# One graph layer on one core: the edge stage in six parts instead of five, with tables, sort operations, loads and bias in another order

## The chip, the core and the metric

The kernel runs on one core of a Trainium2 chip. The metric is the device time of one execution in microseconds (us). The core's engines are TensorE (PE; its weight loads are listed as PEld), VectorE (DVE), ScalarE (ACT), GpSimd (POOL) and SyncE (SP), which issues transfers. Each engine runs its own list of instructions in order and meets the others through semaphores.

## The reference, cut to what matters

```
xn = layernorm(x)                                   # 3125 nodes x 256
h  = xn @ weight_l
agg = segment_sum(edge_weight[:, None] * h[dst], src, 3125)   # 50000 edges
x  = x + agg + bias_l + xn @ weight_r + bias_r + linear_attention(xn) + bo
x  = x + layernorm(z + moe(z)) * gamma + beta,  z = layernorm(x)   # 16 experts, top 2
```

For every edge a row of `h` is fetched by `dst`, scaled, and added to the row `src` of its node. The change touches only this first half, the edge stage.

## The kernel before, in words

The 3125 nodes stand as 25 tiles (buckets) of 128 rows in `m.Y`. The 50000 edges stand as 125 partitions x 400 columns. The columns are cut into parts (`PARTS`); each part is sorted by bucket on the core itself, then its edges are fetched and added.

**Start (L298 to L411, L817 to L855).** SP loads `src`, `dst` and the edge weights and then the nodes in five pieces; ACT's queue loads two tables of constants and the weights. DVE makes the statistics of the nodes and sorts part 0 meanwhile. POOL normalises 25 tiles (L343), adds up three biases, adds them to all nodes in one instruction (L351), and then turns to the fetches. PE transposes and projects each tile; ACT copies `h` out; SP stores it to `h_table`.

**Sorting a part (DVE).** `count_part` compares the buckets and makes a running count, `order_part` turns counts into slots, `slots_of` splits a slot into row (of 128, twice), group of 256 edges and pair, `pair_numbers` and `keep_rows` make the list of pairs. PE's `sum_counts` and `turn_rows` serve them. Then blocks of 10 columns go through `show` (DVE builds one-hots and codes) and `place` (PE adds them up in two banks, 20 matmuls a block). After the last block `read_table` (DVE) decodes the banks: `index` for POOL, `pairs` for ACT. Until `index` of a part is there, POOL can't fetch for it.

**Fetching (POOL, L363).** Two indirect DMAs per group of 256 edges, into a ring of 16 groups. SP waits for each landing, tells PE (`arrived`), and gives a slot of the ring free when the pairs of the group eight back are done.

**Pair steps.** A pair is one group and one bucket: part k has `GROUPS[k] + 24` of them, in all 317. In step J, ACT makes two 128x128 matrices of weights (a square and a ReLU each, L421 and L425, six steps ahead), PE multiplies them with the fetched rows (L584) into one of three banks, and DVE adds the bank to the node tile two steps later (L777). PE's step J waits until the sum of step J-3 is added. Into these steps the work on later parts is laid by step number: in part k, `show` of part k+1 at evenly spread steps, `place` one step later, `read_table(k+1)` at the ninth step from the end, and the sort of part k+2 at steps 4, 9, 14, 20 and 26. From step 48 on, one of 25 attention tiles takes eight steps each (`keys` and `accumulate` on PE, `square` on ACT, L787 and L794 on DVE); `fold_kv` follows, and then 25 mix matmuls, one every second step. In the last part SP also loads the experts' `w1` (16 x 512 KB).

The lines that set the order in the pair steps:

```
add_pair(k, j)                                                  # PE
if j - 1 in shows and place(k + 1, shows[j - 1]): ...
add(kb, J - LATE - J0[kb])                                      # DVE
if j in shows: show(k + 1, shows[j])
if k + 1 < PN and j == PAIRS[k] - 9: read_table(k + 1)
```

## Time and profile before

| | us |
|---|---|
| median of 3 runs | 1121.55 (1119.41 to 1123.85) |
| profiled execution | 1121.06 |
| its span | 1118.8 |
| PE busy | 891.2 |
| ACT busy | 685.3 |
| DVE busy | 610.1 |
| POOL busy | 572.2 |

The span runs from the first to the last instruction. The edge stage takes the first 699 us of it; routing, the experts and the combination follow, and the change doesn't touch them. Busy shares over the whole span mix stages with different limits, so the rows below are taken by stretch. "idle ... <-" names what ended an engine's wait. PEclk is the granted share of TensorE's full clock.

### The profile page before, as it was taken

The page shows a single profiled execution, that of the slowest core. Times are in us where ns is not written, and L with a number is a line of the kernel's source. Part 1 is how long each engine was busy: PE and PEld are TensorE (multiplying, and loading weights), DVE is VectorE, ACT ScalarE, POOL GpSimd, SP SyncE. Part 2 cuts the span into 40 slices and gives each one's busy share as a digit, 9 for nine tenths or more (in the row PEclk, how much of TensorE's full clock was granted, in tenths as well). Part 3 has the DMA queues.
Part 4 walks back from the last instruction along what each step waited for, and adds up shares of the span by engine and source line. Part 5 has one row for each costly group of instructions (what it writes and reads, how often), then busy time and mean ns, then how long its engine had stood idle before and what let it go on. Part 6 is the DMA issues. An engine that isn't in the chain of part 4 may idle for free. (4 is left out here: it accounts for less than half of the span.)

```text
span 1118.8 us, 22140 instructions
## 1 busy us (share of the span) xinstructions
PE 891.2 (80%) x5038; PEld 726.8 (65%) x5039; DVE 610.1 (55%) x1477; ACT 685.3 (61%) x1933; POOL 572.2 (51%) x527
## 2 busy tenths in 40 slices
PE   0954787778967989989889888660599999999795
PEld 0743575556746767767667666550599999999453
DVE  4898877786688756666644333673122222222275
ACT  0627479456946879878799984650355555555342
POOL 0588707872487774777777775177500000000573
PEclk9978799899999999999998999555699999999798
DMA  8432202231223332333333566934122222221353
GB/s 256 146 109 72 86 14 71 77 99 39 62 72 100 100 104 61 101 100 96 97 103 104 163 229 207 313 138 163 53 72 70 70 70 70 70 70 61 91 159 110
DMA packets 75159, 118.84 MB, mean 106 GB/s; under 512 B 12881, under 2 KB 54914, under 8 KB 75074
## 3 DMA queue, kind: packets, MB, share of 16 engines
q0 software_dynamic: 23712, 64.78, 19.2%
q1 hardware_dynamic: 39186, 41.29, 11.2%
q10 hardware_dynamic: 12176, 11.77, 3.3%
q8 instruction: 36, 0.59, 0.2%
q14 instruction: 49, 0.40, 0.1%
HBM read 90.87 MB, written 26.92 MB: 105 GB/s over the span
## 5 line engine op out<-in xcount | busy, mean ns | idle before, releaser
L363 POOL DMA_INDIRECT w_all<-h_table,w_all x394 | 427.0, 1084 | 193.0 <-issue 105.4
L584 PE MATMUL bank<-w_all,spread 128*128 x1268 | 320.0, 399 | 59.4 <-DVE nodes L777 41.6
L584 PEld LDWEIGHTS bank<-w_all,spread 128*128 128x128 f32 x1268 | 242.5, 198 | 121.5 <-issue 89.1
L421 ACT ACTIVATE spread<-constants,w_all 128x128 f32<-128x128 f32 x634 | 216.6, 389 | 108.3 <-PE bank L584 108.0
L425 ACT ACTIVATE spread<-spread,w_all 128x128 f32<-128x128 f32 x634 | 273.8, 479 | 0.0
L777 DVE TENSOR_TENSOR nodes<-nodes,bank 128x256 f32 x317 | 133.0, 420 | 198.3 <-PE bank L584 174.8
L1410 POOL DMA_INDIRECT w_all<-expert_out,fetch_row x50 | 47.8, 956 | 248.5 <-issue 247.6
L1249 ACT COPY w_now<-w_all 128x1024 f32 x64 | 66.9, 1046 | 127.2 <-PE bank L1316 70.1
L1316 PEld LDWEIGHTS bank<-tile_zT,w_now 128*128 128x128 f32 x1024 | 126.0, 194 | 3.2
L1316 PE MATMUL bank<-tile_zT,w_now 128*128 128x128 f32 x1024 | 126.3, 277 | 0.0
L490 PE MATMUL bank<-column_codes,onehot_row 125*128 125x268 bf16 (+2 forms) x800 | 96.6, 275 | 36.2 <-DVE column_codes L732 36.2
L1332 PE MATMUL bank<-w_all,tile_hT 128*128 x512 | 120.9, 379 | 0.0
L490 PEld LDWEIGHTS bank<-column_codes,onehot_row 125*128 125x128 bf16 x800 | 73.5, 99 | 61.9 <-DVE column_codes L732 46.8
L1352 DVE COPY tile_zT<-bank 128x256 f32<-128x256 f32 x64 | 27.2, 425 | 133.6 <-PE bank L1304 133.6
L1332 PEld LDWEIGHTS bank<-w_all,tile_hT 128*128 128x128 f32 x512 | 92.3, 190 | 10.0
L1262 ACT ACTIVATE tile_hT<-bank,b_columns 128x128 f32<-128x128 f32 x256 | 72.7, 366 | 9.7 <-PE bank L1316 7.5
L1361 DVE COPY tile_y<-bank 128x256 f32<-128x256 f32 x64 | 27.2, 425 | 84.3 <-PE bank L1332 84.3
L954 POOL DMA_INDIRECT routed_z<-normed_nodes,scatter_row x50 | 50.3, 1005 | 43.5 <-DVE scatter_row L1133 28.6
L1304 PE MATMUL bank<-constants,tile_z 128*128 128x128 f32 x128 | 25.0, 278 | 46.0 <-DMA tile_z<-routed_z 46.0
L728 DVE TENSOR_TENSOR onehot_row<-w_all 125x2560 bf16<-125x2560 bf16 x40 | 59.4, 1484 | 0.0
L732 DVE TENSOR_TENSOR column_codes<-onehot_pair,w_all 125x730 bf16<-125x730 bf16 (+2 forms) x120 | 53.7, 503 | 0.0
L544 PE MATMUL bank<-w_all 128*128 128x512 f32 x100 | 47.1, 592 | 0.0
(223 smaller groups left out, 991.4 us busy)
## 6 DMA issues: line engine op xcount, KB each, us to landing
w_all<-in_L_ffn_w_dram SPq DMA_DIRECT2D x32, 512.0 KB, 5.4
tile_z<-routed_z SPq DMA_DIRECT2D x64, 128.0 KB, 2.0
expert_out<-tile_y ACTq DMA_DIRECT2D x64, 128.0 KB, 1.7
h_table<-w_all SPq DMA_DIRECT2D x25, 256.0 KB, 2.1
w_all<-h_table,w_all POOLq DMA_INDIRECT x394, 2.8
out_dram<-w_all SPq DMA_DIRECT2D x24, 128.0 KB, 1.9
nodes<-in_x_dram SPq DMA_DIRECT2D x4, 640.0 KB, 17.3
routed_z<-zeros SPq DMA_DIRECT2D x17, 128.0 KB, 1.7
```

Of the source, the lines that this page charges most:

```text
L363: G.indirect_dma_start(m.fetched[:, g_all % RING, h, :], None, m.h_table, bass.IndirectOffsetOnAxis(ap=index[:, k % 2, g, h:h + 1], axis=0 ...
L421: A.activation(spread[:, J % RSP, h, :], m.iota[:, 0:P], ACT.Square, scale=-1.0, bias=pairs[:, k % 2, 0, h, j:j + 1]).then_inc(s["act_link ...
L425: A.activation(spread[:, J % RSP, h, :], spread[:, J % RSP, h, :], ACT.Relu, scale=pairs[:, k % 2, 2, h, j:j + 1], bias=pairs[:, k % 2, 1, ...
L490: last = T.matmul(place_bank[h][:, 0:CODES[k]], rowhot[e, B % 2, n // 2, h * P:(h + 1) * P, n % 2], cols[:, n // 2, :, n % 2], start=False ...
L584: last = T.matmul(pair_tile[J % 3], spread[:, J % RSP, h, :], m.fetched[:, bass.ds(at, 1), h, :].rearrange("p a d -> p (a d)"), start=(h = ...
L728: c.link(V.tensor_tensor(rowhot[e, B % 2, :, :, :], iota2[e, 0:256, :].unsqueeze(1).to_broadcast([EP, hb, 256, 2]), in_pairs(row_of[e, at] ...
L732: last = V.tensor_tensor(cols[:, :, ng + f * np_:ng + (f + 1) * np_, :], hp, in_pairs(code[e, 1 + f, at]).unsqueeze(2).to_broadcast([EP, h ...
L777: V.tensor_tensor(tile, tile, pair_tile[J % 3].unsqueeze(1), ALU.add).then_inc(s["added"], 1)
L1249: nc.scalar.copy(w1_now[:, k % 2:k % 2 + 1, :, :].rearrange("p a c f -> p a (c f)"), m.w1_sb[:, bass.ds(expert, 1), :, :].rearrange("p a c ...
L1262: last = nc.scalar.activation(hT[:, k % 2, f * P:(f + 1) * P], b_hT[k % 2][:, f * P:(f + 1) * P], ACT.Relu, bias=m.b1_cols[:, bass.ds(expe ...
L1316: last = T.matmul(b_hT[b][:, f * P:(f + 1) * P], w1_now[:, b, c, f * P:(f + 1) * P], zT[:, b, c * P:(c + 1) * P], start=(c == 0), stop=(c ...
L1332: last = T.matmul(b_y[b][:, 0:D], hT[:, b, f * P:(f + 1) * P], m.w2_sb[:, bass.ds(expert, 1), f, :].rearrange("p a f -> p (a f)"), start=( ...
```

## The change

The columns go in six parts of 40, 50, 70, 80, 80, 80 instead of five of 40, 60, 100, 100, 100. That makes 200 groups instead of 197 and 344 pairs instead of 317; a last group of at most 128 edges is fetched by one DMA, so there are 395 instead of 394. In part k the blocks of part k+1 are shown at steps 0, 2, 4, ..., each is placed three steps later, the table is read one step after the last place (step 12, 16 or 18), and the sort of part k+2 stands in the 20 steps behind it. The running count is 25 scans, one for each bucket, instead of one; two operations that made slots become 25, one for each bucket, which write slot by slot, so that the sum behind them reads in order; the row one-hot of a block is five operations instead of one. The edge weights are the first load on ACT's queue, then the small table (768 instead of 3268 columns), then the large one. POOL adds the bias tile by tile, from tile 10 of the normalisation on. The table of part 0 is read before its pair numbers are made. `w1` is loaded every second group from the last part's second group on, and the attention's fold moves from step 252 to step 254.

```diff
-PARTS = (40, 60, 100, 100, 100)
+PARTS = (40, 50, 70, 80, 80, 80)
...
+LAST_HALF = [2 - (EP * n <= (2 * g - 1) * P) for n, g in zip(PARTS, GROUPS)]
...
+PLACE_LATE = 3
...
-FOLD = J0[PN - 1] + 8
+FOLD = KV_FIRST + KV_EVERY * NT + 6
...
+def halves(k, g):
+
+    return range(LAST_HALF[k] if g == GROUPS[k] - 1 else 2)
...
-    n = PARTS[k + 1] // HB
-    return {2 + q * (PAIRS[k] - 14) // n: q for q in range(n)}
+    return {2 * q: q for q in range(PARTS[k + 1] // HB)}
+
+
+def table_step(k):
+
+    return 2 * (PARTS[k + 1] // HB) + 2
...
-            for to, of in ((src_i, m.src), (dst_i, m.dst), (ew_i.bitcast(F32), m.ew)):
+            for to, of in ((src_i, m.src), (dst_i, m.dst)):
...
-                    for x in range(NE) if k == PN - 1 else ():
-                        if W1_FIRST + x * (GROUPS[k] - 1 - W1_FIRST) // (NE - 1) != g:
-                            continue
+                    if k == PN - 1 and g % 2 == 0 and 2 <= g <= 2 * NE:
+                        x = g // 2 - 1
                         if x == 0:
                             sp.wait_ge(s["weff_ready"], 1)
-                            sp.wait_ge(s["bias_added"], 1)
+                            sp.wait_ge(s["bias_added"], NT)
...
-            for t in range(NT):
+            def normalise(t):
                 if t % TB == 0:
                     pool.wait_ge(s["norm_ready"], t // TB + 1)
                 wait(pool, s["xt_psum"], t - TB)
                 G.tensor_scalar(xn[:, t % 6, :], m.Y[:, t, :], rstd[:, t:t + 1], shift[:, t:t + 1], ALU.mult,
                                 ALU.add).then_inc(s["xn_ready"], 1)
+
+            def add_bias(t):
+                pool.wait_ge(s["xn_ready"], t + 1)
+                G.tensor_tensor(m.Y[:, t, :], m.Y[:, t, :], bias[:, :], ALU.add).then_inc(s["bias_added"], 1)
+
+            for t in range(2 * TB):
+                normalise(t)
             pool.wait_ge(s["w_loaded"], w_total)
             G.tensor_tensor(bias[:, :], biases[:, 0, :], biases[:, 1, :], ALU.add).then_inc(s["bias_link"], 1)
             pool.wait_ge(s["bias_link"], 1)
             G.tensor_tensor(bias[:, :], bias[:, :], biases[:, 2, :], ALU.add).then_inc(s["bias_link"], 1)
             pool.wait_ge(s["bias_link"], 2)
-            pool.wait_ge(s["xn_ready"], NT)
-            G.tensor_tensor(m.Y[:, :, :], m.Y[:, :, :], bias[:, :].unsqueeze(1).to_broadcast([P, NT, D]),
-                            ALU.add).then_inc(s["bias_added"], 1)
+            for t in range(2 * TB, NT):
+                normalise(t)
+                add_bias(t - 2 * TB)
+            for t in range(NT - 2 * TB, NT):
+                add_bias(t)
...
-                    for h in range(2):
+                    for h in halves(k, g):
...
+            act.dma_start(ew_i.bitcast(F32)[e, :], m.ew.rearrange("(p t) -> p t", p=EP)).then_inc(s["edges"], 16)
+            act.dma_start(packed.bitcast(F32), m.consts[:, K_END:K_END + H_END // 2]).then_inc(s["packed"], 16)
             act.dma_start(m.C[:, :], m.consts[:, 0:K_END]).then_inc(s["consts"], 16)
-            act.dma_start(packed.bitcast(F32), m.consts[:, K_END:K_END + H_END // 2]).then_inc(s["packed"], 16)
...
-                if t % 5 == 4 and 9 <= t:
-                    if place(0, (t - 9) // 5):
-                        close_places(0)
+                if t in (14, 19, 24):
+                    place(0, (t - 14) // 5)
             project(NT - 1)
+            place(0, 3)
+            close_places(0)
...
-                    if j - 1 in shows and place(k + 1, shows[j - 1]):
+                    if j - PLACE_LATE in shows and place(k + 1, shows[j - PLACE_LATE]):
                         close_places(k + 1)
-                    if k + 2 < PN and j == 6:
+                    if k + 2 < PN and j == table_step(k) + 6:
                         sum_counts(k + 2)
-                    if k + 2 < PN and j == 24:
+                    if k + 2 < PN and j == table_step(k) + 16:
...
-                hot, _ = hot_of(k)
-                V.tensor_tensor(hot, bucket[e, edges_of(k)].unsqueeze(1).to_broadcast([EP, NT, n]), iota_b[e, :, 0:n],
-                                ALU.is_equal).then_inc(s["counted"], 1)
+                hot, run = hot_of(k)
+                twos = [EP, NT, n // 2, 2]
+                V.tensor_tensor(hot.rearrange("p b (q r) -> p b q r", r=2),
+                                in_pairs(bucket[e, edges_of(k)]).unsqueeze(1).to_broadcast(twos),
+                                iota2[e, 0:NT, :].unsqueeze(2).to_broadcast(twos), ALU.is_equal).then_inc(s["counted"], 1)
                 dve.wait_ge(s["counted"], k + 1)
-                c.link(V.tensor_tensor_scan(running[e, 0:NT * n], onehot[e, 0:NT * n], onehot[e, 0:NT * n], 0.0, ALU.add, ALU.max))
+                for b in range(NT):
+                    last = V.tensor_tensor_scan(run[:, b, :], hot[:, b, :], hot[:, b, :], 0.0, ALU.add, ALU.max)
+                c.link(last)
...
-                c.link(V.tensor_tensor(base[e, 1:NT], base[e, 1:NT], run[:, 0:NT - 1, n - 1], ALU.subtract))
-                c.link(V.tensor_tensor(run, run, base[e, :].unsqueeze(2).to_broadcast([EP, NT, n]), ALU.add))
-                c.link(V.tensor_tensor(run, run, hot, ALU.mult))
+                by_slot = chosen_slot[e, 0:NT * n].rearrange("p (t b) -> p t b", b=NT)
+                for b in range(NT):
+                    last = V.scalar_tensor_tensor(by_slot[:, :, b], run[:, b, :], base[e, b:b + 1], hot[:, b, :], ALU.add, ALU.mult)
+                c.link(last)
...
-                c.link(V.tensor_reduce(slot[e, 0:n], run.rearrange("p b t -> p t b"), AX_X, ALU.add))
+                by_slot = chosen_slot[e, 0:NT * n].rearrange("p (t b) -> p t b", b=NT)
+                c.link(V.tensor_reduce(slot[e, 0:n], by_slot, AX_X, ALU.add))
...
-                c.link(V.tensor_tensor(rowhot[e, B % 2, :, :, :], iota2[e, 0:256, :].unsqueeze(1).to_broadcast([EP, hb, 256, 2]),
-                                       in_pairs(row_of[e, at]).unsqueeze(2).to_broadcast([EP, hb, 256, 2]), ALU.is_equal))
+                rows_at = in_pairs(row_of[e, at])
+                for x in range(hb):
+                    last = V.tensor_tensor(rowhot[e, B % 2, x, :, :], iota2[e, 0:256, :],
+                                           rows_at[:, x:x + 1, :].to_broadcast([EP, 256, 2]), ALU.is_equal)
+                c.link(last)
...
+            read_table(0)
             pair_numbers(0)
+            encode(slice(COL0[1], EC))
             keep_rows(0)
-            read_table(0)
-            encode(slice(COL0[1], EC))
             count_part(1)
             order_part(1)
             slots_of(1)
             pair_numbers(1)
+
+            dve.wait_ge(s["bias_added"], NT)
...
-                    if k + 1 < PN and j == PAIRS[k] - 9:
+                    if k + 1 < PN and j == table_step(k):
                         read_table(k + 1)
                     if k + 2 < PN:
-                        if j == 4:
+                        if j == table_step(k) + 2:
                             count_part(k + 2)
-                        if j == 9:
+                        if j == table_step(k) + 8:
                             order_part(k + 2)
-                        if j == 14:
+                        if j == table_step(k) + 10:
                             slots_of(k + 2)
-                        if j == 20:
+                        if j == table_step(k) + 12:
                             pair_numbers(k + 2)
-                        if j == 26:
+                        if j == table_step(k) + 18:
```

POOL's list at the start, in the kernel before (`w_all` holds normalised tiles and biases, `nodes` is `m.Y`):

```order
L343 TENSOR_SCALAR w_all<-nodes,w_all 128x256 x25
L346 TENSOR_TENSOR w_all<-w_all 128x256
L348 TENSOR_TENSOR w_all<-w_all 128x256
L351 TENSOR_TENSOR nodes<-nodes,w_all 128x6400
L363 DMA w_all<-h_table,w_all 128x256 x394
```

and in the changed kernel, up to the first of 25 bias tiles:

```order
L344 TENSOR_SCALAR w_all<-nodes,w_all 128x256 x10
L354 TENSOR_TENSOR w_all<-w_all 128x256
L356 TENSOR_TENSOR w_all<-w_all 128x256
L344 TENSOR_SCALAR w_all<-nodes,w_all 128x256
L349 TENSOR_TENSOR nodes<-nodes,w_all 128x256
```

The one instruction on 6400 columns is gone; 25 on 256 columns stand in its place. 15 of them alternate with normalisations, so that the last normalisation stands behind 16 additions.

DVE's list at the start of a part with ten blocks to show, before (part 2; L728 is the row one-hot of a `show`, L777 the add of a pair, L654 and L657 the count of part 4):

```order
L728 TENSOR_TENSOR onehot_row<-w_all 125x2560
L730 TENSOR_TENSOR column_codes<-onehot_group,w_all 125x5x98
L732 TENSOR_TENSOR column_codes<-onehot_pair,w_all 125x5x146 x3
L777 ISA
L777 TENSOR_TENSOR nodes<-nodes,bank 128x256
L792 RECIPROCAL kv_scale<-kv_root 128x8
L794 SCALAR_TENSOR_TENSOR w_all<-bank,kv_scale 128x512
L777 ISA
L777 TENSOR_TENSOR nodes<-nodes,bank 128x256
L654 TENSOR_TENSOR w_all<-w_all 125x2500
L657 SCALAR_TENSOR_TENSOR w_all<-w_all 125x2500
```

and in the changed kernel (part 2, eight blocks; L742 is the row one-hot, L782 the add of a pair):

```order
L742 TENSOR_TENSOR onehot_row<-w_all 125x512 x5
L745 TENSOR_TENSOR column_codes<-onehot_group,w_all 125x5x80
L747 TENSOR_TENSOR column_codes<-onehot_pair,w_all 125x5x128 x3
L782 ISA
L782 TENSOR_TENSOR nodes<-nodes,bank 128x256
L782 ISA
L782 TENSOR_TENSOR nodes<-nodes,bank 128x256
L736 TENSOR_TENSOR onehot_group<-w_all 125x400
L738 TENSOR_TENSOR onehot_pair<-w_all 125x640
L742 TENSOR_TENSOR onehot_row<-w_all 125x512 x5
```

Two adds stand between one `show` and the next, and no sort does until all blocks are shown.

## Rows read from the trace of the kernel before

**Rows 1.** Windows of line L363 (the fetches): stretch and its length, POOL busy (count), PEclk, DMA

```profile
260.60:290.40 29.80, 0.00 (x0) 1.00 0.03 6
...
570.00:692.40 122.40, 92.69 (x98) 0.96 0.52 165
...
sum 617.10, POOL 427.04; mean POOL 47.45
```

**Rows 2.** Waits of POOL, 75 to 700 us: total us, times, longest us

```profile
POOL w_all L363 <- DVE w_all L742: 74.5, 5, 30.0
POOL w_all L363 <- SPq L325: 13.1, 43, 0.3
```

**Rows 3.** Windows, all engines: PE, PEld, DVE, ACT, POOL busy (count), PEclk, DMA

```profile
97.00:141.60 44.60, 29.98 (x147) 23.83 (x148) 36.12 (x55) 24.07 (x68) 36.63 (x27) 0.80 0.28 80
260.60:290.40 29.80, 27.22 (x166) 21.51 (x165) 21.96 (x48) 22.74 (x66) 0.00 (x0) 1.00 0.03 6
```

**Rows 4.** Timeline of POOL at the start: start us, us, instruction, count, idle before

```profile
34.70 4.24 POOL L343 TENSOR_SCALAR w_all<-nodes,w_all 128x256 f32<-128x256 f32 x5 [5.00 <-DVE w_all L642]
...
59.15 0.72 POOL L346 TENSOR_TENSOR w_all<-w_all 128x256 f32<-128x256 f32 x1
...
60.76 11.52 POOL L351 TENSOR_TENSOR nodes<-nodes,w_all 128x6400 f32<-128x6400 f32 x1
75.39 1.14 POOL L363 DMA_INDIRECT w_all<-h_table,w_all  x1 [3.11 <-DVE w_all L742]
```

**Rows 5.** Timeline of DVE at the start

```profile
16.36 0.37 DVE L822 TENSOR_SCALAR w_all<-w_all 125x400 int32<-125x400 int32 x1 [14.95 <-DMA w_all<-in_edge_weight_dram]
...
24.04 1.20 DVE L671 TENSOR_TENSOR w_all<-w_all,slot_base 125x1000 f32<-125x1000 f32 x1
...
60.96 11.33 DVE L695 SCALAR_TENSOR_TENSOR quad<-constants,quad 128x1 f32<-128x1 f32 x1
...
80.73 3.28 DVE L657 TENSOR_TENSOR_SCAN w_all<-w_all 125x1500 f32<-125x1500 bf16 x1
...
86.00 1.72 DVE L671 TENSOR_TENSOR w_all<-w_all,slot_base 125x1500 f32<-125x1500 f32 x1
```

**Rows 6.** Timeline of DVE in part 1: one show between two adds

```profile
268.50 0.41 DVE L724 TENSOR_TENSOR onehot_group<-w_all 125x490 bf16<-125x490 bf16 x1
268.82 0.53 DVE L726 TENSOR_TENSOR onehot_pair<-w_all 125x730 bf16<-125x730 bf16 x1
...
272.46 0.42 DVE L777 TENSOR_TENSOR nodes<-nodes,bank 128x256 f32 x1
273.09 0.42 DVE L777 TENSOR_TENSOR nodes<-nodes,bank 128x256 f32 x1 [0.21 <-DVE nodes L777]
```

**Rows 7.** Timeline of PE in the same place: place, accumulate, pairs, keys

```profile
272.61 2.56 PE L490 MATMUL bank<-column_codes,onehot_row 125*128 125x268 bf16 x20 [2.00 <-DVE column_codes L732]
275.01 0.38 PE L552 MATMUL bank<-w_all 128*128 128x128 f32 x2
...
276.27 1.13 PE L584 MATMUL bank<-w_all,spread 128*128 x4
277.24 1.88 PE L544 MATMUL bank<-w_all 128*128 128x512 f32 x4
278.96 2.75 PE L584 MATMUL bank<-w_all,spread 128*128 x12
```

**Rows 8.** Timeline of DVE in part 2: the sum that makes slots

```profile
343.78 4.63 DVE L677 TENSOR_REDUCE slot<-w_all 125x100 f32<-125x2500 f32 x1
```

**Rows 9.** Timeline of ACT: squares of two steps in a row

```profile
88.75 0.69 ACT L421 ACTIVATE spread<-constants,w_all 128x128 f32<-128x128 f32 x2
...
90.11 0.69 ACT L421 ACTIVATE spread<-constants,w_all 128x128 f32<-128x128 f32 x2
```

**Rows 10.** Timeline of PE after the attention's fold

```profile
596.46 2.07 PE L584 MATMUL bank<-w_all,spread 128*128 x4 [2.64 <-DVE nodes L777]
```

**Rows 11.** Line L584 (pair matmuls): ns min/median/max, first and last start us

```profile
L584 PE MATMUL bank<-w_all,spread x1268: 377/379/791, 97.4 to 697.6; 128*128 x182
```

More of the change, by code:

```diff
@@ L210 @@
 BACK = 8
+PLACE_LATE = 3
 KV_FIRST, KV_EVERY = J0[1] + 4, 8
[L212 removed]
+FOLD = KV_FIRST + KV_EVERY * NT + 6
 MIX_FIRST, MIX_EVERY = FOLD + 12, 2
[L214 to L224 removed]
+assert MIX_FIRST + MIX_EVERY * (NT - 1) + 3 < JT
+def halves(k, g):
+    return range(LAST_HALF[k] if g == GROUPS[k] - 1 else 2)
+LANDINGS = [list(itertools.accumulate(len(halves(k, g)) for k in range(PN) for g in range(GROUPS[k]) if (G0[k] + g) % RING == r))
+            for r in range(RING)]
 def show_steps(k):
[L229 to L230 removed]
+    return {2 * q: q for q in range(PARTS[k + 1] // HB)}
+def table_step(k):
+    return 2 * (PARTS[k + 1] // HB) + 2
 def tile_at(J, first, every):
@@ L416, in spread_weights @@
                 wait(act, s["paired"], J - RSP + 1)
-                mine = [h for h in range(2) if by_act(J, h)]
-                first = c.n
-                for h in mine:
-                    c.n += 1
+                for h in range(2):
                     A.activation(spread[:, J % RSP, h, :], m.iota[:, 0:P], ACT.Square, scale=-1.0,
                                  bias=pairs[:, k % 2, 0, h, j:j + 1]).then_inc(s["act_link"], 1)
-                for n, h in enumerate(mine):
-                    act.wait_ge(s["act_link"], first + n + 1)
+                for h in range(2):
+                    act.wait_ge(s["act_link"], 2 * J + h + 1)
                     A.activation(spread[:, J % RSP, h, :], spread[:, J % RSP, h, :], ACT.Relu,
-                                 scale=pairs[:, k % 2, 2, h, j:j + 1], bias=pairs[:, k % 2, 1, h, j:j + 1]).then_inc(s["spread_act"], 1)
+                                 scale=pairs[:, k % 2, 2, h, j:j + 1], bias=pairs[:, k % 2, 1, h, j:j + 1]).then_inc(s["spread_made"], 1)
             def square(i):
@@ L579, in add_pair @@
                 pe.wait_ge(s["arrived"], pe.snap(arrivals & 511, min_val=1, max_val=GT))
-                wait(pe, s["spread_act"], ACT_MADE[J])
-                wait(pe, s["spread_dve"], DVE_MADE[J])
+                pe.wait_ge(s["spread_made"], 2 * (J + 1))
                 wait(pe, s["added"], J - 2)
@@ L753, in read_table @@
                 V.tensor_scalar(neg_p, abs_p, -1.0, None, ALU.mult).then_inc(s["table"], 1)
-            def spread_weights(J):
-                k = max(q for q in range(PN) if J0[q] <= J)
-                j = J - J0[k]
-                if by_act(J, 0):
-                    return
-                dve.wait_ge(s["table"], k + 1)
-                wait(dve, s["paired"], J - RSP + 1)
-                V.tensor_scalar(spread[:, J % RSP, 0, :], m.iota[:, 0:P], pairs[:, k % 2, 0, 0, j:j + 1], pairs[:, k % 2, 1, 0, j:j + 1],
-                                ALU.is_equal, ALU.mult).then_inc(s["spread_dve"], 1)
             mixes = 0
@@ L847, in _ @@
             pair_numbers(1)
+            dve.wait_ge(s["bias_added"], NT)
             keep_rows(1)
-            dve.wait_ge(s["bias_added"], 1)
-            for J in range(LEAD):
-                spread_weights(J)
             for k in range(PN):
```

21 lines of the change are left out of this document (4 added, 17 removed).

## Prediction

> **What bounds the kernel now.** I read the windows of the fetch line first, then POOL's waits, then all engines in the same windows, and last the timelines of one show and of the start. The pair steps run from 97.4 to about 698 us [rows 11], more than half of the span. POOL fetches through all of that time but for gaps: from 260.60 to 290.40 it issues nothing at all, and in the last part 98 fetches take 122.40 us, 1.25 each [rows 1]. Its waits say why. It waited 74.5 us in all, at most 30.0 at once, for `index` of a part (L742), while for a free place in the ring it never waited longer than 0.3 us [rows 2]. So the ring is never full; the fetches are the bound, and the late reading of the tables costs POOL some 71 us of it (74.5 less the 3.11 at the start [rows 4]). The reader should then see that PE doesn't rest in such a gap: from 260.60 to 290.40 it is busy for 27.22 of 29.80 us [rows 3]. Part of the gap is paid for out of the ring. The second limit therefore lies close behind the first, and the question is what the pair steps take when fetches no longer hold them up.
>
> **The start.** DVE's L695, an instruction on one column, lasts 11.33 us from 60.96 on [rows 5]; POOL's bias instruction runs from 60.76 for 11.52 us [rows 4]. DVE is held for as long as POOL works, and `read_table(0)` stands behind it, so that the first fetch begins at 75.39. The Trainium skill says in "SBUF — State Buffer", section "SBUF: two separate sides", that the two engines share a port pair as a lock which is held for a whole instruction; the trace agrees (11.33 against 11.52). By that rule 25 short instructions let DVE in between, but hold it up 25 times while it shows part 0.
>
> POOL's normalisation takes 4.24 us for five tiles, 0.85 each, and an addition on one tile 0.72 [rows 4]. So 15 tiles from number 10 on cost 15 x 1.6 = 24 us. Edge weights land last of three loads in one queue and DVE waits 14.95 us for them [rows 5]; with two queues and a smaller table I take 4 us off, bounds 0 and 8. Tile 10 is then normalised from about 36 on, tile 24 until 60, PE's last place ends at about 65.5, `index` is there at 66.4 and the last bias tile at 68. First fetch: 68, 7 us earlier, 0.6 later than `index` alone would have it (67.4, an estimate from about 1 us between the two). From first fetch to first pair DVE's list takes 97.4 - 75.4 = 22.0 us [rows 4, 11]; the pair numbers of part 0 and their copy move into this stretch (some twelve short operations, 2.4 by the estimate of 0.2 each below), and 50 columns instead of 60 take 1.0 off. From 67.4 that gives 90.8 for the first pair: **-6.6 us**. Bounds: if POOL's mixed pairs take 2.3 instead of 1.6 us the last normalisation is 10 us later and 3 us are lost; with the 8 us of the loads, 12 are won.
>
> **Small operations.** L671 takes 1.20 us for 1000 elements and 1.72 for 1500 [rows 5], so 1.04 ns an element and 0.16 fixed; a scan takes 3.28 for 1500 [rows 5], so 2.1 ns an element. Of the fixed part some hides: L726 begins 0.32 us after L724, which lasts 0.41 [rows 6]. A part of 80 columns then costs, in three bursts: the count, a bf16 comparison at half of L671's rate (1.2, an estimate) and 25 scans of 0.17 + 0.07, **6.9**; the slots, ten short operations of some 0.2 (the fixed part and little else) and 25 x (0.083 + 0.07), **6.0**; the sum, now read in order, 2000 x 1.04 + 0.16 = 2.3 (4.63 for 2500 read across [rows 8]), and seven short ones, **3.8**. That is 16.7 us; for 100 columns it is now, by the same slopes, 1.5 + 5.3, 2.0 + 2 x 2.8, and 4.6 + 1.5, so 20.5, about equal by the column. The Trainium skill's "VectorE: DVE Perf Modes", section "The TRN2 errata", gives (N+151)/0.96 ns for an fp32 operation on two tensors, which the two rows of L671 bear out. By it alone, with nothing hidden, 25 operations on 80 columns take 6.0 us instead of 4, and the same fixed part makes the scans 2 us longer: 4 us a part, 16 us in all. No row shows writes across slots (bounds: as the reads across, 0.7 ns an element more, 1.4 us a part; or nothing).
>
> **The pair steps, piece by piece.** PE: a pair 0.87 (2.75 for three with the tail of the last), accumulate 275.01 to 276.27, keys 277.24 to 278.96, so 3.0 for an attention tile, a place of 268 columns 2.40 (272.61 to 275.01) [rows 7], so 2.07 for 232, 1.9 for 212, 1.5 for 172. DVE: an add 0.63, a show 3.96 to the next add [rows 6]; by elements (5920 of 6460) 3.65 at 232, 3.45 and 3.1 at 212 and 172, and 0.1 for its split row operation. PE adds up to 344 x 0.87 + 71 + 75 for attention + 22 for mixes + 16 = 483 us, against 470 before (317 pairs, larger places): 27 pairs more cost 23 us, smaller blocks give 11 back.
>
> (a) Show steps, two a block: two adds and a show, 0.63 + 3.75 + 0.35 (the second add to the next show, its 0.42 less some overlap) = 4.75; PE has 1.74 + 2.07 and a quarter of 3.0, 4.6. Both nearly full, so they get in each other's way; I add 0.4 a block. 24 x 4.75 + 7 x 4.6 + 5 x 4.3 + 36 x 0.4 + 6 for attention on DVE = **188**. Before, PE waited 2.00 us for a show [rows 7]; with the place three steps later that goes, and what is late next is DVE itself.
> (b) Sort steps, 20 a part in parts 0 to 3: 20 pairs 17.4, counts 2.8, attention 7.5, and of each burst of DVE what exceeds two pairs (1.74): 5.2 + 4.3 + 2.1. 39 each, 32 in part 0 without attention: **149**.
> (c) The rest of parts 0 to 3, 80 steps at PE's pace with attention in the last three: **94**; 5 more for part 0's lower clock, granted 0.80 before 141.60 [rows 3]: **99**.
> (d) Part 4's other 48 steps: pairs 42, three attention tiles 9, fold 7 (PE waited 2.64 [rows 10], and two small products), mixes 6: **64**.
> (e) Part 5: ACT makes a pair in 90.11 - 88.75 = 1.36 us [rows 9], slower than PE with its mixes; 64 less the 8 that are ready: **76**.
>
> Sum 576, instead of 601 from 97.4 to about a microsecond behind 697.6 [rows 11]: **-25.2 us**; the loop ends at 666.8. Fetches hide under it: 395 x 1.25 = 494 us, plus the 53 by which they exceed it now (427.04 busy, less 394 x 0.95 [rows 1]), from 68 on, end at 615 if the ring is never full. In (a) a group goes in 4.0 us, POOL makes one in 2.8; there the ring fills, 16 groups ahead, and this lead covers (c) to (e), where a group goes in 1.9 us. If DVE's shorter operations free POOL, nothing is won by it. SP's `w1` loads, earlier and behind the same waits, are covered by this lead too; without it each would cost a late arrival of 1 to 2 us, 16 in all, some 25 us. Stages behind the edge stage stay as they are.
>
> **Sum.** 1121.06 (the profiled execution, 0.5 below the median) - 6.6 - 25.2 = **1089 us**. The two terms don't overlap: one ends where the loop begins.
>
> **Rivals.**
> 1. Fetches bind again. If shows and sorts cost PE and DVE less than (a) and (b), the loop ends with POOL: 615 and the 6 us from its last fetch (692.4 [rows 1]) to the end, so 621, 77 us earlier: 1044. For it: PE's sum of 483 has room. Against it: show steps use groups more slowly than POOL fetches, so the ring must fill and POOL wait.
> 2. Slower, by the bunched shows. A `show` needs the place of two blocks before, a place needs its show, pairs stand before and behind both on PE, and PE and DVE are equally full in (a). If the chain runs in turn (show 3.75, place 2.07, two pairs 1.74, attention 0.75: 8.3 a block instead of 5.2), 36 blocks cost 112 us more, 1200. It decides from 5.2 + 32 / 36 = 6.1 us a block on; at 6.6 the time is 1139. For it: a quarter less PE clock alone makes 4.6 into 5.8. Against it: pairs are three steps deep in banks and places three steps late, enough to run beside the next show.
> 3. The gaps were covered. PE was busy 91% in them [rows 3]; if taking them out moves PE's idle time elsewhere, the loop stays at 601, only the start is won, 1114. If PE's present share (470 of 601) held with its larger work, the loop would be 618, 1131. Unhidden operations in the bursts, as the Trainium skill's formula has them, lie on the same way: 16 us onto the forecast, 1105, to which I give 0.1 within the forecast's chance.
>
> **How the numbers follow.** Forecast, 1068 to 1112: 0.55. Rival 1, below 1068: 0.18. Rival 3, 1112 to 1131: 0.16. Rival 2, above that: 0.11. The range of 8 in 10 leaves out the lower half of rival 1 and most of rival 2: 1052 to 1121. A measurement here can tell 0.5%, 5.6 us, from no change. Faster (below 1116): 0.55 + 0.18 + 0.05 = 0.78. Same: 0.10. Slower (above 1127): 0.12.
>
> **What would show it.** Right: POOL's wait for L742's successor falls from 74.5 to under 10 us and a wait for the ring takes its place, tens of us; the first fetch at 66 to 70, the first pair near 91; no DVE instruction of 11 us at the start; 4.8 to 5.6 us between shows; ACT's wait for PE near nothing in part 5. Wrong: no ring waits, with POOL the last to end (rival 1); shows more than 6 us apart (rival 2); scans or slot operations at over 0.3 us each; a first fetch after 73.

## The result: slower, and the profile after

The changed kernel takes 1143.8 us (median; 1140.8 to 1148.6), the kernel before 1122.7 beside it: ratio 1.0188, 95% interval 1.0154 to 1.0221. (Each ratio below is likewise to the kernel before, measured beside that run.) The forecast was 1089, its range ended at 1121. The profiled execution has a span of 1142.8 us; the pair steps run from 94.9 to 722.8, 627.9 us instead of 601.2.

Waits of the changed kernel from 94 to 723 us (engine, tile, line, who was waited for; total us, times, longest us):

```profile
POOL w_all L373 <- SPq L327: 146.6, 68, 9.6
...
PE bank L591 <- DVE nodes L782: 74.1, 32, 6.3
...
PE bank L591 <- ACT spread L432: 15.7, 15, 1.8
DVE slot_bits L755 <- PE bank L486: 15.4, 5, 4.3
...
PE bank L591 <- SPq L320: 0.6, 2, 0.4
...
POOL w_all L373 <- DVE w_all L757: 0.3, 1, 0.3
```

POOL's wait for a table went from 74.5 us to 0.3 and its wait for a place in the ring from at most 0.3 at once to 9.6, 146.6 in all [rows 2]. That is what the forecast wanted to see, and the time still rose. The waits of PE in the kernel before, from 97 to 699 us, which the prediction does not use, tell why:

```profile
PE bank L584 <- DVE nodes L777: 41.6, 13, 5.5
PE bank L490 <- DVE column_codes L732: 36.2, 27, 2.4
...
PE bank L584 <- SPq L318: 12.1, 11, 2.2
...
PE bank L584 <- ACT spread L425: 4.3, 3, 2.7
```

L318 is the announcement of an arrival, L425 (L432 after) the ReLU that ends one of ACT's matrices. PE waited 12.1 us for arrivals in the whole loop, nearly all of it in the last part; POOL's 74.5 us without work were almost all paid out of the ring. Of the 36.2 us that PE waited for a show in front of a place nothing is left after, and its wait for arrivals fell to 0.6. But its wait for sums (L777, L782) grew by 32.5 and its wait for ACT's matrices by 11.4.

The windows of the pair steps (stretch, length; PE, PEld, DVE, ACT, POOL busy with counts; PEclk; DMA), before and after:

```profile
97.40:698.60 601.20, 505.69 (x2687) 395.01 (x2687) 392.25 (x809) 449.69 (x1290) 408.99 (x381) 0.95 0.33 98
```

```profile
94.90:722.80 627.90, 531.14 (x2804) 419.19 (x2804) 416.02 (x1203) 484.69 (x1399) 373.02 (x377) 0.94 0.31 94
```

PE's idle time is the same, 95.5 and 96.8 us; its busy time rose by 25.4. So the early tables could win 12.1 us at the most, not what POOL had waited; the waits that went came back as others, and the new work came on top.

The same reading for every run, numbered in the order in which they are told below ("half clock": pairs whose four matmuls take over 1.3 us, where 1.03 is usual; counted in the trace):

| kernel | pair steps, us | PE busy | PE idle | pairs at half clock |
|---|---|---|---|---|
| before | 601.2 | 505.7 | 95.5 | 21 of 317 |
| changed | 627.9 | 531.1 | 96.8 | 28 of 344 |
| changed, five parts (1) | 607.6 | 512.6 | 95.0 | 29 |
| and long sort operations (2) | 603.2 | 508.2 | 95.0 | 25 |
| before, new start (3) | 601.2 | 505.7 | 95.5 | 18 |
| before, tables later (4) | 620.3 | 512.8 | 107.5 | 23 |
| changed, sort in pieces (5) | 602.8 | 528.4 | 74.4 | 20 of 344 |
| before, place 3 later (6) | 622.3 | 528.1 | 94.2 | 39 |
| changed, shows spread (7) | 645.0 | 536.9 | 108.1 | 32 of 344 |
| (6) with filler (8) | 636.5 | 571.9 | 64.6 | 18 |
| (3), place beside next show (9) | 593.7 | 508.3 | 85.4 | 21 |
| and sort in pieces (10) | 583.4 | 506.3 | 77.1 | 11 |
| and tables earlier (11) | 571.3 | 513.9 | 57.4 | 24 |
| and long operations at the start (12) | 571.2 | 503.5 | 67.7 | 16 |

### The profile page after: what moved, and what is told of

It is laid out like the page before. It is cut to its first block and busy times, and to the rows that moved or that the text cites. A ratio compares the mean times of both kernels' runs of the same rounds, so it can differ in the third digit from the quotient of the medians.

```text
span 1142.8 us, 23292 instructions
## 1 busy us (share of the span) xinstructions
PE 915.3 (80%) x5153; PEld 749.6 (66%) x5154; DVE 631.3 (55%) x1978; ACT 720.2 (63%) x2041; POOL 539.9 (47%) x552
## 3 DMA queue, kind: packets, MB, share of 16 engines
q10 hardware_dynamic: 12306, 11.33, 3.0%
## 5 line engine op out<-in xcount | busy, mean ns | idle before, releaser
L373 POOL DMA_INDIRECT w_all<-h_table,w_all x395 | 392.1, 993 | 250.1 <-SPq L327 146.6
L591 PE MATMUL bank<-w_all,spread 128*128 x1376 | 361.3, 408 | 96.8 <-DVE nodes L782 74.1
L591 PEld LDWEIGHTS bank<-w_all,spread 128*128 128x128 f32 x1376 | 264.7, 201 | 178.5 <-issue 143.9
L432 ACT ACTIVATE spread<-spread,w_all 128x128 f32<-128x128 f32 x688 | 297.5, 480 | 0.0
L428 ACT ACTIVATE spread<-constants,w_all 128x128 f32<-128x128 f32 x688 | 234.8, 389 | 96.8 <-PE bank L591 96.6
L782 DVE TENSOR_TENSOR nodes<-nodes,bank 128x256 f32 x344 | 144.2, 419 | 162.5 <-PE bank L591 131.6
L497 PE MATMUL bank<-column_codes,onehot_row 125*128 125x232 bf16 (+3 forms) x800 | 83.9, 258 | 0.0
L742 DVE TENSOR_TENSOR onehot_row<-w_all 125x512 bf16<-125x512 bf16 x200 | 73.9, 434 | 0.0
L1305 PE MATMUL bank<-constants,tile_z 128*128 128x128 f32 x128 | 25.0, 278 | 45.7 <-DMA tile_z<-routed_z 45.7
L747 DVE TENSOR_TENSOR column_codes<-onehot_pair,w_all 125x640 bf16<-125x640 bf16 (+3 forms) x120 | 50.0, 471 | 0.0
## 6 DMA issues: line engine op xcount, KB each, us to landing
nodes<-in_x_dram SPq DMA_DIRECT2D x4, 640.0 KB, 16.2
```

Of the source, the lines that this page charges most:

```text
L373: G.indirect_dma_start(m.fetched[:, g_all % RING, h, :], None, m.h_table, bass.IndirectOffsetOnAxis(ap=index[:, k % 2, g, h:h + 1], axis=0 ...
L428: A.activation(spread[:, J % RSP, h, :], m.iota[:, 0:P], ACT.Square, scale=-1.0, bias=pairs[:, k % 2, 0, h, j:j + 1]).then_inc(s["act_link ...
L432: A.activation(spread[:, J % RSP, h, :], spread[:, J % RSP, h, :], ACT.Relu, scale=pairs[:, k % 2, 2, h, j:j + 1], bias=pairs[:, k % 2, 1, ...
L497: last = T.matmul(place_bank[h][:, 0:CODES[k]], rowhot[e, B % 2, n // 2, h * P:(h + 1) * P, n % 2], cols[:, n // 2, :, n % 2], start=False ...
L591: last = T.matmul(pair_tile[J % 3], spread[:, J % RSP, h, :], m.fetched[:, bass.ds(at, 1), h, :].rearrange("p a d -> p (a d)"), start=(h = ...
L742: last = V.tensor_tensor(rowhot[e, B % 2, x, :, :], iota2[e, 0:256, :], rows_at[:, x:x + 1, :].to_broadcast([EP, 256, 2]), ALU.is_equal)
```

## The experiments

### Which part of the change costs what: runs 1 to 3

**1. Five parts instead of six.**

```diff
-PARTS = (40, 50, 70, 80, 80, 80)
+PARTS = (40, 60, 100, 100, 100)
```

(`w1` is loaded and the attention folded at the steps of the kernel before, and two buffers share memory with weights that are no longer read.)

> The changed kernel with five parts of 40, 60, 100, 100, 100 columns instead of six; shows, tables, sorts, start as changed. Theory A (the cost is PE's work: 27 more pairs, and nothing was to be won from the fetches): PE's busy time in the pair steps falls from 531 by 27 pairs x 1.0 less 17 for the larger places, to some 521, and the time to about 1134. Theory B (the cost is the bunching of shows and sorts, which makes the adds late): PE's idle time stays near 96 or grows with the larger blocks (36 x 0.4 = 14), and the time stays at 1140 to 1150.

1127.9 us, ratio 1.0068 (1.0051 to 1.0085). PE's busy time fell by 18.5 (10 expected), its idle time stayed: Theory A for this part, with a time 6 us below its 1134. Six parts cost 1.2% of the 1.9%.

**2. And the long operations of the sort and the row one-hot.**

```diff
-for b in range(NT): last = V.tensor_tensor_scan(run[:, b, :], hot[:, b, :], ...)
+V.tensor_tensor_scan(running[e, 0:NT * n], onehot[e, 0:NT * n], ...)
...
```

> The changed kernel with five parts (as in the run with five parts) and with the sort's and the row one-hot's operations of the kernel before (one scan, two operations on all buckets, one row one-hot of 2560 elements); shows, places, tables and sort steps as changed. Theory A (the short operations cost DVE time in bursts, during which no sum is added): about 10 us less than with five parts alone, 1118. Theory B (bunching the sort into 20 steps costs, whatever its operations): no change, 1125 to 1130.

1119.5 us, ratio 0.9984 (0.9965 to 1.0002): the short operations cost 0.84%, some 9 us, near Theory A's 1118. Half of it is at the start: the first pair stands at 92.8 instead of 96.9, and the two sorts there, of 40 and 60 columns, take 20.2 us with the short scans, choices and sums and 16.2 with the long ones. For a part of 100 columns the two forms are even. Its scans, choices and sum, by form from 300 to 600 us, in run 1:

```profile
L668 DVE TENSOR_TENSOR_SCAN w_all<-w_all 125x100 f32<-125x100 bf16 x25 | 6.5, 342 | 0.0
L684 DVE SCALAR_TENSOR_TENSOR w_all<-w_all,slot_base 125x100 f32<-125x100 f32 x25 | 6.0, 400 | 0.0
...
L690 DVE TENSOR_REDUCE slot<-w_all 125x100 f32<-125x2500 f32 x1 | 2.8, 2750 | 0.0
```

and in run 2:

```profile
L667 DVE TENSOR_TENSOR_SCAN w_all<-w_all 125x2500 f32<-125x2500 bf16 x1 | 5.4, 5366 | 0.0
L687 DVE TENSOR_REDUCE slot<-w_all 125x100 f32<-125x2500 f32 x1 | 4.6, 4574 | 0.0
...
L681 DVE TENSOR_TENSOR w_all<-w_all,slot_base 125x2500 f32<-125x2500 f32 x1 | 2.8, 2764 | 0.0
L682 DVE TENSOR_TENSOR w_all<-w_all 125x2500 f32<-125x2500 f32 x1 | 2.8, 2761 | 0.0
```

That is 15.3 us against 15.6: the short scans and choices take 1.6 us more, and the sum, which reads in order, gives it back. The rows of the changed kernel's pair steps (DVE, by form):

```profile
L742 DVE TENSOR_TENSOR onehot_row<-w_all 125x512 bf16<-125x512 bf16 x180 | 63.5, 418 | 0.0
...
L667 DVE TENSOR_TENSOR_SCAN w_all<-w_all 125x80 f32<-125x80 bf16 x75 | 16.5, 297 | 0.1
L683 DVE SCALAR_TENSOR_TENSOR w_all<-w_all,slot_base 125x80 f32<-125x80 f32 x75 | 16.5, 358 | 0.1
```

16.5 us of scans over three parts are 0.22 each, about the estimate (0.24); the choices, also 0.22, were put at 0.15. A block's row one-hot takes five times 0.35 of new time (63.5 by 180). In the kernel before, by form from 300 to 600 us, it was one instruction of 1.49, so 0.27 a block less than now; forecast 0.1:

```profile
L728 DVE TENSOR_TENSOR onehot_row<-w_all 125x2560 bf16<-125x2560 bf16 x20 | 29.7, 1486 | 0.0
```

Over 36 blocks that makes some 10 us more for DVE, the largest difference that these rows show in the pair steps, which run 2 shortens by 4.4 us. Sort and one-hot were not taken back one by one, so this share is read from rows and not tested.

**3. The start alone.** In the kernel before: edge weights first, small table, bias tile by tile, table of part 0 before its pair numbers.

> The kernel before with the start of the changed one alone: edge weights first on ACT's queue, small table, bias tile by tile, the table of part 0 read before its pair numbers. The forecast said 6.6 us sooner for the first pair, the changed kernel showed 2.5 (94.9 after 97.4): 1120 by the trace, 1116 by the forecast. With five parts the first pair should stand at 95 to 96.

1116.0 us, ratio 0.9955 (0.9938 to 0.9971); first pair at 92.8 instead of 97.4, earlier than the 95 to 96 expected. The start is a gain of 0.45%, of which the changed kernel lost a part to its short operations. What lies between runs 2 and 3, the bunching of shows and sorts, the place three steps late and the early tables together, is 0.3%, with intervals that meet: together they brought nothing. PE's wait for arrivals in the pair steps is 11.6 us in run 3 and 8.3 in run 2, so by this row the early tables took away some 3 us; none of the three was tested alone here. The four steps add up to the 1.9%: -0.45 + 0.3 + 0.84 + 1.2.

### Were the fetches the bound: run 4

```diff
-                    if k + 1 < PN and j == PAIRS[k] - 9:
+                    if k + 1 < PN and j == PAIRS[k] - 5:
                         read_table(k + 1)
```

> The kernel before with one edit: a part's table is read at the fifth step from the end instead of the ninth, some 4 x 1.8 = 7 us later in each of four parts, which makes POOL's gaps longer by 28 us. If the fetches are the bound, as the forecast's first step said, the time rises by all of it, to about 1148. If the gaps are covered by the groups that are ahead (PE waited for arrivals 12.8 us, all in the last part), only the last part's delay shows: 1122 to 1130.

1140.1 us, ratio 1.014 (1.0069 to 1.0211): between the two. The waits from 90 us on:

```profile
POOL w_all L363 <- DVE w_all L742: 89.1, 4, 33.5
...
PE bank L584 <- SPq L318: 23.1, 18, 3.3
...
ACT spread L421 <- DVE w_all L753: 11.5, 4, 4.1
...
PE bank L584 <- ACT spread L425: 4.7, 4, 3.2
```

In the pair steps POOL's wait for tables rose from 71.4 (the 74.5 less the 3.11 of the start) to 89.1, by 17.7 us and not by 28, and the time rose by 18.5. So a later table costs about as much as it makes POOL wait. Of the 19.1 us that the loop became longer, 11.0 are PE's wait for arrivals and 7.1 its busy time (table above); why the same matmuls took longer stays open. ACT, which needs the table six steps ahead of a part, waited 11.5 us for it here and not at all before, but PE's wait for ACT's matrices hardly rose (4.3 to 4.7). That an earlier table can bring little is no contradiction: before, the table came about when the ring ran out, and only 12.1 us of PE's time were left to win.

### The step of the sum that failed: run 5

Measured from the sums' ends in the changed kernel, the sort steps (b) took 40.2, 45.7, 44.2 and 48.9 us, 179 for the forecast's 149; the other four pieces were 190.6, 107.6, 65.5 and 85.0 for 188, 99, 64 and 76. The timelines of DVE and of PE in part 3, at the first burst and the second:

```profile
448.79 0.70 DVE L755 TENSOR_SCALAR slot_bits<-bank 128x232 int32<-128x232 int32 x2 [4.30 <-PE bank L486]
...
452.74 1.19 DVE L662 TENSOR_TENSOR w_all<-w_all 125x2000 bf16<-125x2000 bf16 x1
453.97 5.53 DVE L667 TENSOR_TENSOR_SCAN w_all<-w_all 125x80 f32<-125x80 bf16 x25
459.80 0.42 DVE L782 TENSOR_TENSOR nodes<-nodes,bank 128x256 f32 x1 [0.30 <-DVE w_all L667]
...
470.50 5.51 DVE L683 SCALAR_TENSOR_TENSOR w_all<-w_all,slot_base 125x80 f32<-125x80 f32 x25
```

```profile
460.71 3.77 PE L591 MATMUL bank<-w_all,spread 128*128 x8 [6.30 <-DVE nodes L782]
...
470.35 2.75 PE L591 MATMUL bank<-w_all,spread 128*128 x12
477.21 3.78 PE L591 MATMUL bank<-w_all,spread 128*128 x8 [4.12 <-DVE nodes L782]
482.21 3.65 PE L591 MATMUL bank<-w_all,spread 128*128 x8 [1.22 <-ACT spread L432]
```

While DVE counts, no sum is added; three banks are soon full, and PE stops for 6.30 us. Behind the stop two pairs take 3.77 us, where three took 2.75 at 470.35: the granted clock from 460.70 to 464.40 is 0.50, its lower level, 1.2 of 2.4 GHz. The run cuts each sort into 15 pieces, one a step (parts 0 and 1) or every second step:

```diff
-                        if j == table_step(k) + 2:
-                            count_part(k + 2)
...
+                        at = sort_steps(k)
+                        n = at.index(j) if j in at else None
+                        if n == 0:
+                            compare_part(k + 2)
+                        elif n is not None and n <= 5:
+                            scan_part(k + 2, range(5 * n - 5, 5 * n))
+                        elif n == 6:
+                            bases_of(k + 2)
+                        elif n is not None and n <= 11:
+                            choose_part(k + 2, range(5 * n - 35, 5 * n - 30))
...
```

> The changed kernel, six parts and all, with one edit: in the pair steps the sort is cut into 15 pieces (compare, five scans of five buckets, bases, five choices of five buckets, slots, numbers), one a step in parts 0 and 1 and one every second step in parts 2 and 3, instead of three bursts. The forecast's sum missed most in the sort steps: 149 us forecast, 179 measured. If the bursts do that (no sum is added for 7 to 9 us, PE stops for up to 6.3 us and then runs pairs at half clock), the stops go and the time falls by 15 to 25 us, to 1119 to 1129. If it is DVE's or PE's work as such that sets the pace there, it stays at 1138 to 1145.

1116.9 us, ratio 0.9952 (0.9931 to 0.9972), 27 us less than the changed kernel, a little more than expected. The 20 sort steps of a part take 38.0, 43.6, 32.0 and 34.5, together 148; some pieces of parts 2 and 3 now stand in the steps behind them, which take 112 instead of 108. The windows of part 3's sort steps, changed kernel and this one:

```profile
442.30:491.20 48.90, 35.39 (x169) 26.60 (x168) 31.90 (x110) 27.23 (x75) 19.58 (x22) 0.83 0.19 57
```

```profile
429.20:463.70 34.50, 31.95 (x172) 24.20 (x171) 22.65 (x75) 26.28 (x75) 18.60 (x21) 0.95 0.25 74
```

The same matmuls within two or three; 13.5 us of idle PE became 2.6, and the clock rose from 0.83 to 0.95. DVE is less busy too, since the last pieces lie behind this window. The Trainium skill's "Perfetto Trace Analysis", section "Optimizing Scalar/DVE Operations", says that where VectorE isn't saturated but causes bubbles on other engines, breaking up instructions may let work be done sooner. Run 5 agrees where other work comes between the pieces (27 us saved); run 1 against run 2 shows no gain from 25 short scans in a row (6.5 us for one of 5.4).

### A later place: runs 6 to 9

**6. The kernel before, each place three steps behind its show.**

```diff
-if j - 1 in shows and place(k + 1, shows[j - 1]): ...
+if j - 3 in shows and place(k + 1, shows[j - 3]): ...
```

> The kernel before with one edit: each place three steps behind its show instead of one. PE waited 36.2 us for shows in front of places there. If this wait is real cost, it goes: about 1090 to 1100. If it only moves to the next add (the changed kernel lost it to pairs), 1115 to 1123. If the fetches bind, the loop can't end sooner: no change.

1143.3 us, ratio 1.0191 (1.0154 to 1.0227): none of the three. PE's idle time is the same to 1.3 us, its busy time 22.4 more. The 36.2 us in front of places came back: PE's wait for sums grew from 41.6 to 63.4 and its wait for arrivals from 12.1 to 21.1. PE's timeline at a show in part 2:

```profile
345.77 3.18 PE L584 MATMUL bank<-w_all,spread 128*128 x14
352.87 2.07 PE L584 MATMUL bank<-w_all,spread 128*128 x4 [3.92 <-DVE nodes L777]
...
356.99 2.08 PE L584 MATMUL bank<-w_all,spread 128*128 x4
```

Before, the place stood in the way and PE stopped for 2.00 us, then had 2.56 us of work [rows 7]. Now the place lies behind a pair that waits for a sum, and PE stops through the whole show, 3.92 us; after that a pair takes 2.07. Pairs at half clock went from 21 to 39. "TensorE: Matmul & The Clock Gate" in the Trainium skill, section "HAM oscillation — how this bites in real kernels", says that gaps of idle PE throw its clock back; the rows agree: 2.00 us did not, 3.92 did.

**7. The changed kernel with shows, tables and sorts at the old steps, place still three later.**

```diff
-return {2 * q: q for q in range(PARTS[k + 1] // HB)}
+return {2 + q * room // n: q for q in range(n)}
```

> The changed kernel with six parts, but the shows evenly spread over a part again, the table at the ninth step from the end and the sorts at steps 4, 9, 14, 20, 26 (in part 4 a show every fourth step and the table at step 35, since the fold needs the bank); the place stays three steps late. Theory A: nothing changes but a few us for later tables, 1140 to 1155. Theory B: PE's waits in front of pairs fall from 96 towards the 59 of the kernel before, the time to about 1105 to 1115. If the early tables were worth what the forecast said (fetches bind), it gets slower by tens of us: 1170 and more.

1165.2 us, ratio 1.0400 (1.0383 to 1.0417). Theory B is false as put, and the number lies between Theory A's and what was expected if the fetches bind. With the late tables POOL waits 144.7 us for them, and PE 15.2 us for arrivals instead of 0.6: 14.6 of the 17.1 us by which the loop is longer than in the changed kernel. So beside six parts and a late place, the early tables did earn something. Spread out, a place three steps late also no longer falls beside the next show, as in run 6; in the changed kernel's own order (a show every second step) it does. How much each adds was not taken apart.

**8. Run 6 with zeros.** 20 matmuls of zeros into the open sums, beside each show but a part's first.

> The kernel before with the place three steps later, and with 20 matmuls of zeros (the shape of a place's, into the same open sums) behind the pair that follows each show but the first of a part: 32 x 2.4 = 77 us more work for PE. Theory C (the clock): pairs no longer run at half clock, and the time falls in spite of the work, from 1143 to 1115 to 1130. Theory A (PE's work sets the time): it rises, to 1150 to 1220.

1156.1 us, ratio 1.0300 (1.0247 to 1.0353). By its time this is Theory A. But 77 us of added work cost 13, and the pairs at half clock fell from 39 to 18: the work kept the clock up, and what that gained did not pay for the work.

**9. Real work beside the show.** Run 3, with each place one step behind the next show:

```diff
+return {**{j + 1: q for q, j in enumerate(at[1:])}, at[-1] + 2: len(at) - 1}
```

> The kernel before with the changed start, and each place one step behind the next show (the last one two steps behind its own) instead of one step behind its own: PE places the last block while DVE shows the next. Theory C (a stop of PE of 3 us and more lowers its granted clock; PE must have work beside the show): the 36 us in front of places go, no pairs at half clock, 1085 to 1095. Theory D (a later place only moves PE's wait to the next pair, as with the place three steps later): 1116 to 1138. If the fetches are next, PE's waits for arrivals rise from 13 us and it stops near 1100.

1109.4 us, ratio 0.9890 (0.9845 to 0.9935), 7 us less than run 3: the last case of the expectation, though 9 us above its 1100. PE's wait in front of places (35.9 us in run 3) is gone and the pairs at half clock are about as many as there (21 and 18). In exchange its wait for sums grew by 11.4 and its wait for arrivals by 13.3; 20.4 us of that wait now lie in the last part, where the fetches bind:

```profile
PE bank L597 <- SPq L321: 24.9, 24, 2.7
```

### A kernel that beats both: runs 10 to 12

**10. Run 9 with the sort in pieces** between the shows, and with the short scans and choices of the changed kernel.

> As the kernel with the place beside the next show, and the sort with its short operations cut into pieces of five buckets a step, between the shows. If the sorts' bursts hold the adds up (PE's idle time beside count, order and slots is some 23 us in the kernel before, plus adds that queue behind them), it falls by 10 to 20 us below that kernel: 1070 to 1080. If the short operations cost DVE as much as the bursts, no change or some us more.

1103.1 us, ratio 0.9831 (0.9787 to 0.9876): 6 of the 10 to 20 us. The pair steps are 10.3 us shorter; the short operations in the two sorts of the start give 4.4 back (first pair at 96.3 instead of 91.9). The windows of its fetches in the last three parts show what holds it now:

```profile
277.30:408.90 131.60, 102.00 (x98) 0.97 0.32 98
420.50:550.50 130.00, 100.44 (x98) 0.97 0.33 99
550.80:673.10 122.30, 92.73 (x98) 1.00 0.51 166
```

Between parts 3 and 4 POOL has 0.3 us of rest, and PE waits for arrivals about twice as long as in the kernel before (12.1), as in run 9; in the last part the fetches are the bound:

```profile
PE bank L605 <- SPq L333: 23.2, 24, 2.7
```

**11. And tables earlier.**

```diff
-    return {2 + q * (PAIRS[k] - 14) // n: q for q in range(n)}
+    return {2 + q * ((PAIRS[k] - 14) // n if k < 2 else 5): q for q in range(n)}
...
-    return PAIRS[k] - 9
+    return max(show_steps(k)) + 4
```

> The kernel with the place beside the next show and the sort in pieces, with the shows of parts 2 and 3 at every fifth step instead of every sixth and each table two steps behind the last place (before: at the ninth step from the end). There POOL fetched without a gap from 420 on and PE waited 20 us for arrivals in the last part, so there the early table is worth its place: if that is the bound, 15 to 20 us less than 1103, 1083 to 1088. If the denser shows cost what they bring, 1098 to 1105.

1092.8 us, ratio 0.9718 (0.9650 to 0.9785), 10 us less, of 15 to 20 expected. PE's wait for arrivals falls from 23.2 to 3.3:

```profile
PE bank L605 <- SPq L333: 3.3, 5, 0.8
```

The early tables, worth some 3 us of PE's wait in run 2, are worth more where the sums and places no longer hold PE up: with the denser shows that they need, 10 us. PE's idle time fell by 19.7 us, but 24 pairs instead of 11 ran at half clock and its busy time rose by 7.6.

**12. And the long operations for the two sorts of the start.**

> As the kernel with early tables, and the two sorts of the start with the operations of the kernel before (one scan, two operations on all buckets); in the pair steps the sort stays in pieces. The first pair stood at 96.3 with the short operations and at 91.9 with the long ones: 4 us less than that kernel.

1087.6 us, ratio 0.9671 (0.9604 to 0.9737), the fastest: first pair at 92.2 instead of 95.8. Its pair steps:

```profile
92.20:663.40 571.20, 503.49 (x2687) 392.06 (x2687) 392.46 (x947) 449.92 (x1293) 390.20 (x378) 0.96 0.33 103
```

## Why the prediction was wrong

**"The fetches are the bound."** Wrong, and the root of it: on it rests that early tables let the loop fall to what PE and DVE need. It rested on POOL's own waits and on a ring that was never full; neither says that somebody waits for POOL. The row that does, PE's wait for arrivals, had 12.1 us. Rival 3 said this (gaps covered, PE's share unchanged, loop 618, time 1131); it got 0.16. The measured loop is 9.9 us longer than its. The band in which the time fell, above 1131, got 0.11 and was rival 2's, whose sign, shows 6.1 us apart, did not come (5.3). By the chances stated, the range of 8 in 10 holds some 0.72, since half of rival 3 lies outside it too.

**The start, -6.6.** The right way, too much. First fetch at 70.29 (68 forecast), first pair at 94.9 (90.8). DVE's timeline:

```profile
67.64 0.54 DVE L755 TENSOR_SCALAR slot_bits<-bank 128x152 int32<-128x152 int32 x2 [6.22 <-PE bank L486]
...
78.10 3.95 DVE L667 TENSOR_TENSOR_SCAN w_all<-w_all 125x50 f32<-125x50 bf16 x25
...
83.77 4.67 DVE L683 SCALAR_TENSOR_TENSOR w_all<-w_all,slot_base 125x50 f32<-125x50 f32 x25
```

The hold of 11.33 us [rows 5] is gone; the table waits 6.22 us for the last place, and 25 choices of 50 columns take 4.67 us where the estimate gives 3.1. With the long operations the same start has its first pair at 92.8.

**(a) Shows, 188.** Right: 190.6, and rival 2 did not happen; 14.4 of the 188 were an allowance that no row gives. The place three steps late did remove PE's wait. But the forecast's reason, "that goes, and what is late next is DVE itself", held with a show at every second step; run 6 shows the same edit alone costing 1.9%.

**(b) Sorts, 149.** The step of the sum that failed most: 179. It took a burst's cost as its length less two pairs. The lengths were nearly right: in part 3 the three bursts last 6.8, 7.2 and 3.4 us, 17.4 for the 16.7 forecast. (In the working, 1.2 and 25 x 0.24 make 7.2 for the count, not 6.9, and the slots 5.8, not 6.0; the sum of the three is the same.) What failed is what a burst does to PE. For these 20 steps of part 3 the forecast has 27.7 us of PE's work and 11.6 of stops; the window above shows 35.4 of work, at a granted clock of 0.83, and 13.5 of stops. Left out were the clock behind the stop, the table's reading and its wait for the last place (15.4 us for all five tables), and the attention's links that stand in the same steps. Without the bursts run 5 measures 148 (and 5 more behind). Its 1116.9 us lie inside the forecast's range, but still 28 above the forecast, since the other steps that failed stay.

**(c) to (e), 239 together.** 258. The forecast let PE set the pace in (c) and ACT in (e) alone. The windows of part 2's last steps and of part 5:

```profile
365.80:400.10 34.30, 31.83 (x160) 24.16 (x160) 14.30 (x34) 32.69 (x97) 24.89 (x27) 1.00 0.32 97
```

```profile
640.00:722.80 82.80, 76.89 (x328) 59.82 (x326) 35.35 (x84) 80.68 (x239) 54.01 (x57) 1.00 0.57 182
```

In both, ACT is the fuller engine (32.69 of 34.30 us, 80.68 of 82.80). In parts 2 and 3 the eight steps of an attention tile take ACT eight pairs of 1.36 and two operations of its own, and the tiles stand 11.5 us apart; most of them stop PE for 1.0 to 1.2 us at ACT's matrices (L432). In part 5 four pairs were ready at the start where the forecast has eight, and (e) took 85.0 us for 76.

**PE's work.** Put at 483 after and 470 before; the traces have 531.1 and 505.7. The sum of piece prices was 36 us short for the kernel whose trace lay open. Carried over from there, 505.7 + 13 of work and the same 95 of idle time give 614, 38 more than the 576 forecast (measured: 627.9).

**Small operations** were put as equal by the column. For 100 columns that is so (15.3 against 15.6); they cost 0.84% by the small sorts of the start and, as far as rows show, by the row one-hot, 0.27 a block for 0.1. **The signs** named as "right" nearly all came true (ring waits, no table wait, shows 5.3 us apart, no 11 us instruction; not the first pair near 91), in a kernel that got slower: they showed that the change did what it says, not that it pays.

## What to carry to other kernels

A gap of an engine costs only what another engine waits for its product: read the consumer's wait for its product before pricing the producer's gap, and run a sum of pieces on the kernel before, whose answer is known. Work of a helper engine that stands between two links of the main chain should come in pieces no longer than the buffers cover; short instructions in a row are still one piece. When a wait is moved, look for what fills the place where it was: a longer stop can cost its length and then the clock as well.

## What the runs showed of the hardware

After a stop of 2.00 us PE's next work ran at full speed [rows 7]; after 3.92, 4.12 and 6.30 us pairs took 1.9 to 2.07 us instead of 1.03, at a granted clock of 0.50. Over all fourteen traces a pair slower than 1.3 us came behind 59 of 61 stops of over 4 us in front of a pair, behind 65 of 112 stops of 2 to 4 us, and behind 13 of 193 of 1 to 2 us. On DVE, 25 scans or choices of 80 columns in a row take 0.22 us each, though each is listed with 0.30 or 0.36: they overlap, but 25 of them last longer than one scan of all 2000 elements by the slope of [rows 5] (5.5 us for 4.4; measured for 100 columns, 6.5 for 5.4). A sum over 2500 elements takes DVE 2.75 us read in order and 4.57 read across. Beside POOL's one bias instruction of 11.52 us a DVE instruction on one column lasted 11.33 [rows 4, 5]; in the ten traces with 25 short ones in its place no DVE instruction of the start lasts over 3.3 us.
